# First layer: the carry's scale, bias and tanh move from GpSimd and token layout to one ScalarE activation by feature

### What does this kernel compute?

```python
def reference(...):                       # x: 16 sequences x 256 positions x 128 features
    x = L0_attn_x
    xn = _layernorm(x, axis=-1)
    s = _L0_attn_ref(xn, W, b, ln_w, ln_b)          # below
    g = _silu(_L0_ffn_ref(xn, W_in, b_in, W_out))   # 4 trees, depth 5, fan-out 4: per position and
    x = x + s * g                                   # tree 6 nodes are picked and their rows summed
    ...                                             # second layer, not touched by the change
    return x

def _L0_attn_ref(x, W, b, ln_w, ln_b):
    gates = jnp.einsum('bsd,gd->bsg', x, W) + b
    f, i, o, z_raw = jnp.split(gates, 4, axis=-1)
    f, i, o = jax.nn.sigmoid(f), jax.nn.sigmoid(i), jax.nn.sigmoid(o)
    z = jnp.tanh(z_raw)
    def step(c, fioz_t):
        f_t, i_t, o_t, z_t = fioz_t
        c = f_t * c + i_t * z_t
        h = o_t * jnp.tanh(_layer_norm(c, ln_w, ln_b))     # eps 1e-5
        return (c, h)
    ...                                             # scan over the 256 positions, returns all h
```

### What does the change do?

Seven things change, all in the first layer.

- GpSimd no longer computes; after a few constants it issues gathers alone. The wide copies of the norm's weight and bias are not loaded.
- The sigmoids of the input and forget gate move to VectorE: one operation makes f, and the input gate's (tanh + 1) goes into the product with z, without its half, so the carry is twice the reference's.
- For the doubled carry the norm takes four times the epsilon, from a small tile with an epsilon per column, which the reciprocal root's first operation reads.
- The normalised carry is turned back to feature layout by four TensorE transposes into `tp`, and one ScalarE activation reads it there with the weight and bias as its scale and bias per partition, and takes the tanh. It stands earlier in ScalarE's list, behind `gelu` of level 5, tile 1.
- VectorE multiplies the tanh by the output gate ahead of the wait for the tree's tanh, then that with the silu product; all is turned by TensorE in one.
- After that turn one VectorE operation, in place of two, adds the accumulator to x.
- The waits follow: `tp` is also held for the turned norm, `merged` stands for `acc_read`, and `raised` or `f_turned` frees the buffers that `merged` freed.

```diff
@@ -170,13 +170,10 @@
 RSQRT_OPS = 12
 
 
-def rsqrt(dve, ch, out, v, add, half, bits, a, floor=None):
-
-
-    if floor is None:
-        ch.link(dve.tensor_scalar(half, v, add, 0.5, ALU.add, ALU.mult))
-    else:
-        ch.link(dve.tensor_scalar(half, v, floor, 0.5, ALU.max, ALU.mult))
+def rsqrt(dve, ch, out, v, half_eps, half, bits, a):
+
+
+    ch.link(dve.scalar_tensor_tensor(half, v, 0.5, half_eps, ALU.mult, ALU.add))
     ch.link(dve.tensor_scalar(bits, half.bitcast(I32), 1, None, ALU.logical_shift_right))
     ch.link(dve.tensor_scalar(out.bitcast(I32), bits, -1.0, float(0x5F3759DF - 2 ** 31 - 2 ** 22), ALU.mult, ALU.add))
     for _ in range(3):
...
@@ -241,10 +239,11 @@
         scaled = {L: st(f"scaled{L}", 4) for L in (4, 5)}
         spread = {L: st(f"spread{L}") for L in (4, 5)}
         gate_full, gate_kept = st("gate_full", 4), st("gate_kept", 4)
-        fi_ready, c_ready, c_turned, n_ready = st("fi_ready", 2), st("c_ready"), st("c_turned"), st("n_ready")
-        affine, th_ready, t_ready = st("affine"), st("th_ready"), st("t_ready")
+        c_ready, c_turned, n_ready = st("c_ready"), st("c_turned"), st("n_ready")
+        n_turned, th_ready, t_ready = st("n_turned"), st("th_ready"), st("t_ready")
+        eps_set = ctx.semaphore("eps_set")
         raised, f_turned = st("raised"), st("f_turned")
-        acc_read, merged, xn1_ready = st("acc_read"), st("merged"), st("xn1_ready")
+        merged, xn1_ready = st("merged"), st("xn1_ready")
         m_turned, m_kept = st("m_turned"), st("m_kept")
         z_full, z_kept, z_stored = st("z_full"), st("z_kept"), m["z_stored"]
         pre_early, pre_in, weights_in = ctx.semaphore("pre_early_in"), ctx.semaphore("pre_in"), ctx.semaphore("weights_in")
...
@@ -322,13 +321,12 @@
 
         @block.gpsimd
         def _(pool):
-            ch = Chain(ctx, nc, pool, "l0_pool", 0)
+            for k, eps in enumerate((EPS, 4 * EPS, EPS)):
+                pool.memset(half_eps[:, k * GT:(k + 1) * GT], 0.5 * eps).then_inc(eps_set, 1)
             pool.wait_ge(early, 16 * len(EARLY0))
             pool.tensor_copy(pen16[:], w["pen"][:]).then_inc(consts.sem, 1)
             pool.tensor_scalar(halfb[:], m["cols"][:, COLS["b0"]:COLS["b0"] + 4], 0.5, None, ALU.mult).then_inc(halved.sem, 1)
             pool.memset(m["xT_pad"][:, :, 0:TAPS - 1], 0.0).then_inc(padded.sem, 1)
-            pool.wait_ge(late, 16 * len(LATE0))
-            wide = lambda k: w[k][:].unsqueeze(1).broadcast_to([P, GT, D])
 
             def gather(L, r):
                 if L == 4:
...
@@ -343,22 +341,11 @@
                     pool.indirect_dma_start(rows[L][:, r % SLOTS, p, :], None, a[f"table{L}"],
                                             bass.IndirectOffsetOnAxis(ap=at[:, p:p + 1], axis=0)).then_inc(got[L][r % SLOTS].sem, 16)
 
-            def sigmoids(h):
-                pool.wait_ge(gate_kept.sem, gate_kept.after(h, 3))
-                for z in (gi, gf):
-                    pool.tensor_scalar(z[:], z[:], 0.5, 0.5, ALU.mult, ALU.add).then_inc(fi_ready.sem, 1)
-
-            def scale(h):
-                pool.wait_ge(n_ready.sem, n_ready.after(h))
-                ch.link(pool.tensor_tensor(n_[:], n_[:], wide("lnw0"), ALU.mult))
-                pool.tensor_tensor(n_[:], n_[:], wide("lnb0"), ALU.add).then_inc(affine.sem, 1)
-
             for g in range(NG + 2):
                 if on(g - 1):
                     gather(4, GT * (g - 1) + 2)
                 if on(g - 2):
                     gather(5, GT * (g - 2) + 3)
-                    scale(g - 2)
                 if on(g - 1):
                     gather(4, GT * (g - 1) + 3)
                     gather(5, GT * (g - 1) + 0)
...
@@ -370,8 +357,6 @@
                     gather(4, GT * (g) + 1)
                 if on(g - 1):
                     gather(5, GT * (g - 1) + 2)
-                if on(g):
-                    sigmoids(g)
 
         @block.tensor
         def _(pe):
...
@@ -380,7 +365,7 @@
             def tp_free(kind, h):
                 if held:
                     before, g = held[-1]
-                    s = {"x": xT_ready, "pick": chosen[0], "c": n_ready, "m": m_kept}[before]
+                    s = {"x": xT_ready, "pick": chosen[0], "c": n_ready, "n": th_ready, "m": m_kept}[before]
                     pe.wait_ge(s.sem, s.after(g))
                 held.append((kind, h))
 
...
@@ -397,6 +382,13 @@
                 for j in range(GT):
                     ins = pe.transpose(tp[:, j * P:(j + 1) * P], c[:, j * P:(j + 1) * P], m["ident"][:])
                 ins.then_inc(c_turned.sem, 1)
+
+            def turn_n(h):
+                pe.wait_ge(n_ready.sem, n_ready.after(h))
+                tp_free("n", h)
+                for j in range(GT):
+                    ins = pe.transpose(tp[:, j * P:(j + 1) * P], n_[:, j, :], m["ident"][:])
+                ins.then_inc(n_turned.sem, 1)
 
             def turn_m(h):
                 pe.wait_ge(xn1_ready.sem, xn1_ready.after(h))
...
@@ -532,6 +524,7 @@
                     logits(g - 2, 9)
                     weigh(g - 2, 5)
                 if on(g - 4):
+                    turn_n(g - 4)
                     spread_rows(5, GT * (g - 4) + 1)
                 if on(g - 2):
                     weigh(g - 2, 6)
...
@@ -636,7 +629,7 @@
                 act.wait_ge(gate_full.sem, gate_full.after(h, n + 1))
                 if n == 3:
                     if h >= 3:
-                        act.wait_ge(merged.sem, merged.after(h - 3))
+                        act.wait_ge(raised.sem, raised.after(h - 3))
                     ins = act.activation(go[:, h % 3, :], gate_ps[:], ACT.Tanh, bias=halfb[:, 2:3], scale=0.5)
                 else:
                     if n == 0 and h:
...
@@ -691,15 +684,16 @@
                 act.sem_inc(scaled_rows.sem, 1)
 
             def tanh_n(h):
-                act.wait_ge(affine.sem, affine.after(h))
+                act.wait_ge(n_turned.sem, n_turned.after(h))
                 if h:
-                    act.wait_ge(merged.sem, merged.after(h - 1))
-                act.activation(th[:], n_[:], ACT.Tanh).then_inc(th_ready.sem, 1)
+                    act.wait_ge(raised.sem, raised.after(h - 1))
+                act.activation(ids(th[:]), tp[:], ACT.Tanh, scale=m["cols"][:, COLS["lnw"]:COLS["lnw"] + 1],
+                               bias=m["cols"][:, COLS["lnb"]:COLS["lnb"] + 1]).then_inc(th_ready.sem, 1)
 
             def tanh_f(h):
                 act.wait_ge(spread[5].sem, spread[5].after(h * GT + GT - 1))
                 if h:
-                    act.wait_ge(merged.sem, merged.after(h - 1))
+                    act.wait_ge(f_turned.sem, f_turned.after(h - 1))
                 act.activation(t_[:], acc[h % 2][:], ACT.Tanh, scale=0.5).then_inc(t_ready.sem, 1)
 
             act.wait_ge(early, 16 * len(EARLY0))
...
@@ -730,6 +724,7 @@
                     keep_xT(g)
                 if on(g - 3):
                     gelu(5, GT * (g - 3) + 1)
+                    tanh_n(g - 3)
                 if on(g - 1):
                     gelu_top(g - 1, 8)
                 if on(g - 2):
...
@@ -756,8 +751,6 @@
                     keep_ftop(g - 1)
                 if on(g):
                     gelu_top(g, 1)
-                if on(g - 3):
-                    tanh_n(g - 3)
                 for h in (0, 1) if g == NG + 2 else ():
                     keep_z(h)
                 if on(g - 3):
...
@@ -832,9 +825,9 @@
                 dve.tensor_tensor(idx[5][:, r % SLOTS, :], rel5[:], w["base5"][:], ALU.add).then_inc(idx5_ready.sem, 1)
 
             def scan(h):
-                dve.wait_ge(fi_ready.sem, fi_ready.after(h))
-                dve.wait_ge(gate_kept.sem, gate_kept.after(h, 2))
-                ch.link(dve.tensor_tensor(gz[:], gz[:], gi[:], ALU.mult))
+                dve.wait_ge(gate_kept.sem, gate_kept.after(h, 3))
+                ch.mark(dve.tensor_scalar(gf[:], gf[:], 0.5, 0.5, ALU.mult, ALU.add))
+                ch.link(dve.scalar_tensor_tensor(gz[:], gi[:], 1.0, gz[:], ALU.add, ALU.mult))
                 if h:
                     dve.wait_ge(c_turned.sem, c_turned.after(h - 1))
                 for s in range(SG):
...
@@ -843,9 +836,12 @@
                 ins.then_inc(c_ready.sem, 1)
 
             def raise_f(h):
+                dve.wait_ge(gate_kept.sem, gate_kept.after(h))
+                dve.wait_ge(th_ready.sem, th_ready.after(h))
+                ch.mark(dve.scalar_tensor_tensor(ids(th[:]), go[:, h % 3, :], 1.0, ids(th[:]), ALU.add, ALU.mult))
                 dve.wait_ge(t_ready.sem, t_ready.after(h))
                 ch.link(dve.scalar_tensor_tensor(t_[:], t_[:], 1.0, acc[h % 2][:], ALU.add, ALU.mult))
-                dve.scalar_tensor_tensor(ids(t_[:]), go[:, h % 3, :], 1.0, ids(t_[:]), ALU.add, ALU.mult).then_inc(raised.sem, 1)
+                dve.tensor_tensor(t_[:], t_[:], th[:], ALU.mult).then_inc(raised.sem, 1)
 
             def weigh_taps():
```

(20 more changed lines are left out.)

### What does the profiler show before the change?

The page is one execution under the profiler, slowest core; times in us unless marked ns, Lnnn a source line. Parts: engine busy times, 40 slices in busy tenths (PEclk is TensorE's granted clock), DMA queues, the critical chain, the costliest instruction groups (busy, mean ns, idle before and its releaser), DMA issues.

```text
span 1548.2 us, 31156 instructions
## 1 busy us (share of the span) xinstructions
PE 1310.2 (85%) x9368; PEld 894.1 (58%) x9368; DVE 1263.4 (82%) x4138; ACT 1223.6 (79%) x3366; POOL 945.3 (61%) x1472
## 2 busy tenths in 40 slices
PE   6888888788888766799579999999999999999986
PEld 3555666565666543444246666666666666666665
DVE  3267978879796899368689999999999999899985
ACT  2256869778796978577479989989989989989985
POOL 0326463545546463047788778778778778777752
PEclk9989889988998958699799999999999999999998
DMA  4348685767768696269701101111101111111234
GB/s 112 124 149 308 199 311 190 274 218 270 245 211 310 214 362 240 86 181 294 265 22 34 44 12 44 44 44 34 43 12 44 44 44 34 22 33 44 68 94 112
DMA packets 152391, 210.31 MB, mean 136 GB/s; under 512 B 68256, under 2 KB 105504, under 8 KB 152096
## 3 DMA queue, kind: packets, MB, share of 16 engines
q0 software_dynamic: 36864, 134.76, 25.0%
q1 hardware_dynamic: 114240, 70.93, 16.5%
q10 hardware_dynamic: 1120, 2.64, 0.5%
HBM read 168.97 MB, written 26.74 MB: 126 GB/s over the span
## 4 chain that ended last, share of the span: by engine, by line
PE 23%; ACT 17%; issue 8%; POOL 2%; DVE 1%; ACTq 0%; DVEq 0%; POOLq 0%
ACT lo_s_ps L1793 5%; PE lo_qk_ps L1488 4%; PE lo_h_ps L1599 3%; PE lo_s_ps L1551 3%; PE lo_o_ps L1589 2%; ACT L1882 2%; ACT lo_sq L1775 2%; PE lo_v_ps L1499 2%; ACT prepared_then_rounds L1853 2%; PE lo_h_ps L1611 1%; PE lo_s_ps L1538 1%; ACT prepared_then_rounds L1801 1%; PE lo_o_ps L1521 1%; PE lo_ft_ps L1571 1%; PE lo_o_ps L1571 1%
## 5 line engine op out<-in xcount | busy, mean ns | idle before, releaser
L343 POOL DMA_INDIRECT wide<-in_table,l_idx x128 | 128.0, 1000 | 223.3 <-DVE l_idx L825 132.7
L1793 ACT ACTIVATE lo_s_ps<-lo_s_ps,lo_nmx,lo_rn 128x128 f32<-128x128 f32 x504 | 219.5, 439 | 2.0 <-DVE lo_nmx L2107 1.6
L343 POOL DMA_INDIRECT l_rows<-in_table,l_idx x128 | 124.2, 971 | 92.8 <-DVE l_idx L832 56.5
L1982 POOL TENSOR_TENSOR lo_de_kS<-lo_de_S,lo_de_ops 128x384 f32<-128x384 f32 x128 | 159.2, 1244 | 10.0
L448 PE MATMUL l_S<-pre,l_AT 128*128 128x144 f32 (+3 forms) x832 | 133.2, 313 | 24.7 <-ACT l_AT L657 24.0
L666 ACT ACTIVATE l_rows<-l_rows,l_act 128x128 f32<-128x128 f32 x512 | 153.1, 387 | 1.0
L666 ACT ACTIVATE wide<-wide,l_act 128x128 f32<-128x128 f32 x512 | 153.1, 387 | 1.0
L783 DVE CUSTOM_DVE_ANT_0 wide<-wide,xn_tok 128x128 f32<-128x128 f32 x512 | 147.9, 353 | 7.3 <-DMA wide<-in_table,l_idx 5.2
L783 DVE CUSTOM_DVE_ANT_0 l_rows<-l_rows,xn_tok 128x128 f32<-128x128 f32 x512 | 150.7, 358 | 2.5 <-issue 2.4
L448 PEld LDWEIGHTS l_S<-pre,l_AT 128*128 128x128 f32 (+2 forms) x832 | 120.7, 213 | 53.0 <-ACT l_AT L657 38.8
L424 PE MATMUL l_log<-l_xT,top_in 128*128 128x512 f32 (+1 forms) x192 | 124.9, 743 | 17.9 <-ACT l_AT L657 16.3
(11 more groups left out here) (328 smaller groups left out, 3672.4 us busy)
## 6 DMA issues: line engine op xcount, KB each, us to landing
lo_VE<-lo_V SPq DMA_DIRECT2D x64, 128.0 KB, 2.4
scratch_ops<-prepared_then_rounds SPq DMA_DIRECT2D x4, 1792.0 KB, 7.3
lo_de_ops<-scratch_ops SPq DMA_DIRECT2D x16, 448.0 KB, 4.1
lo_de_qo<-scratch_qo SPq DMA_DIRECT2D x16, 256.0 KB, 4.5
scratch_qo<-prepared_then_rounds SPq DMA_DIRECT2D x7, 512.0 KB, 8.7
x_tok<-in_x SPq DMA_DIRECT2D x8, 256.0 KB, 5.3
wide<-in_table,l_idx POOLq DMA_INDIRECT x128
l_rows<-in_table,l_idx POOLq DMA_INDIRECT x128
```

What stands on the lines that cost most here:

```text
L343: pool.indirect_dma_start(rows[L][:, r % SLOTS, p, :], None, a[f"table{L}"], bass.IndirectOffsetOnAxis(ap=at[:, p:p + 1], axis=0)).then_in ...
L1793: ins = act.activation(here, here, ACT.Exp, scale=rn[:, v % 2, j, 2 * k + e:2 * k + e + 1], bias=nmx[:, j, e, k:k + 1], accum_out=sums[:, ...
L1982: link(pool.tensor_tensor(kS[:], both, by_key(n, U0, 3), ALU.mult))
```

### What were the times without the change?

| what | value |
|---|---|
| time, median of 3 runs | 1495.79 us (1495.1 to 1496.27) |
| profiled execution, span first to last instruction | 1548.2 us |
| mean granted TensorE clock | 0.927 |
| busy over the span: PE, DVE, ACT, POOL | 85%, 82%, 79%, 61% |
| stretch 252 to 300 us, busy of 48.00 us: PE, DVE, ACT, POOL | 38.08, 37.94, 36.07, 31.16 us |
| stretch 300 to 348 us, busy of 48.00 us: PE, DVE, ACT, POOL | 43.34, 37.21, 37.34, 18.48 us |

### What did the forecast say?

The prediction saw no full engine, only engines waiting for one another, most clearly ScalarE for the roots. Chain 10 us plus gathers 2 us minus VectorE's 3 us gave 9 us less: 1487 us, between 1474 and 1498.

### Faster or slower?

The kernel now needs 1.2% less time.

The kernel after took 1478.47 us (1475.86 to 1484.13) against 1496.03 us (1495.1 to 1499.69): a ratio of 0.9881, 95% interval 0.9862 to 0.9901, or 17.6 us less.

A forecast was written before the change was run, and what follows sets the result against it.

The forecast's parts named there:

- the conflict between GpSimd and VectorE: At ScalarE's reciprocal roots: GpSimd's two sigmoids beside them slow and delay five steps, about 1 us a round.
- a delay of the gathers behind them: In GpSimd's list: weight and bias additions stand ahead of level 4's last gather; removing them was counted as 2 us.
- The chain behind TensorE's turn of the tree's product: Multiply, add to x, statistics, roots: 1.7 us a round shorter, 1.2 counted, about 10 us over 8 groups.
- Its one operation less: Between TensorE's turn and ScalarE's roots: one operation of 0.69 us leaves the chain.
- no engine was full where the change acts: VectorE, ScalarE and TensorE each busy three quarters to nine tenths of a round, waiting for one another in fixed orders.
- TensorE's transposes: Four new transposes, about 0.7 us, fall where TensorE waits 0.84 us for ScalarE and goes on waiting after.
- The forget gate's operation: One more VectorE operation in a group, at most 0.69 us; charged 0.4 us a group, 3 us in all.
- The strongest way to the other side: TensorE's later waits eat the chain's gain; VectorE's operation and transpose bank cost about 1 us per group: 1504 us; slower: 0.09.

### Why was the prediction right in direction and range, and half the size?

It forecast 1487 us, 8.8 us less, between 1474 and 1498; measured were 17.6 us less, 1478.47 us. The main cause: GpSimd's arithmetic read SBUF and stopped VectorE's dot products, whose two inputs lie in SBUF too. With GpSimd's four operations (weight, bias, two sigmoids) replaced by fills of zeros, which hold GpSimd at least as long but read nothing, so that their results are left out, the kernel before took 1482.36 us against 1496.32 us: 14.0 us of the gain by this alone, and the dot products' busy time fell from 306.9 to 284.3 us. The other 3.6 us are within the noise of the two comparisons. With arithmetic that reads SBUF put back into the kernel after, without use for its result, the time was 1494.94 us and the dot products' busy time 308.5 us. TensorE's granted clock does not explain the gain: an execution of the kernel before with a mean clock of 0.950 took 1493.91 us, one of the kernel after with 0.944 took 1478.64 us.

- The step that failed was the size of the conflict between GpSimd and VectorE. The prediction saw it only at the reciprocal roots and put it at about 1 us a round. In a second profile of the kernel before the roots' steps took 166 ns on average, in the kernel after 167 ns: in that execution the term is nothing. The conflict lay in the dot products, where one of 0.34 us took 2.03 us and the next 1.40 us beside the weight and bias; the first profile has it too, with 1.73 and 1.40 us in the round that the prediction read.
- The weight and bias were counted as a delay of the gathers behind them, 2 us. With GpSimd held 7.3 us per group by fills without reads the kernel after took 1480.98 us in place of 1478.26: the late list cost 2.7 us there, within the noise, which does not contradict the 2 us. With arithmetic that reads SBUF in the same places it took 1494.94 us: the larger cost of the same operations was left out.
- The chain behind TensorE's turn of the tree's product, to which the prediction gave 10 us, gave little. Its one operation less, put back alone, made 1480.96 us of 1478.26 us, 2.7 us, within the noise of both, and ScalarE's wait for the roots at the chain's end was 18.8 us in the whole layer before and 19.6 us after.
- So the direction came right partly by luck: the terms that the sum counted measured 2.7 us for the operation and 2.7 us for the gathers, both within the noise, and nothing for the roots, and the gain came from a cost of the same GpSimd operations that the sum did not hold.
- That no engine was full where the change acts was half right. 27.7 us of useless VectorE operations among the dot products cost 17.5 us: 63% of VectorE's time there is on the path. By that share the dot products' 21.6 us are worth 13.6 us, an estimate, close to the 14.0 us measured without the reads.
- TensorE's transposes cost nothing visible in the round shown, as forecast: they took 0.60 us and TensorE still waited 0.25 us for ScalarE behind them. No run took them by themselves. The forget gate's operation took 0.44 us, 3.5 us over eight groups, close to the 3 us charged.
- The strongest way to the other side, 1504 us through the shared transpose bank and VectorE's extra operation, did not come.

### What carries over to other kernels?

When GpSimd computes beside a VectorE that is nearly always busy, look at the longest instance of each VectorE group, not at its mean alone: 367 ns on average hid instances of 2.03 us. Price an operation taken off GpSimd first by what VectorE runs beside it: where VectorE's operations have two inputs in SBUF, at about its own duration on VectorE (2.5 us of weight and bias cost 2.7 us in the group shown, while the sigmoids, with few dot products beside them, cost 1.5 us in all eight groups), times the share of VectorE's time that reaches the end (63% here), and only then as a delay of what follows in GpSimd's list. And once one engine is relieved, read its largest remaining wait: moving four transposes ahead in TensorE's list gave about 9 us more.

### What did the runs show of the hardware?

- The conflict depends on what GpSimd does, not on how long: beside 128x128 multiplications and additions, which read two inputs, a dot product took 0.59 to 0.61 us, beside operations of that size that read one 0.45 us, beside fills of zeros 0.34 us.
- It goes both ways. With the sigmoids alone left on GpSimd, the one of the forget gate took 1.61 us beside a VectorE mask operation with two inputs, and 0.64 us was the one before it; the mask operation took 1.64 us, and 1.22 us on average in the kernel after:

```profile
311.82 0.64 POOL L347 TENSOR_SCALAR l_gi<-l_gi 128x512 f32<-128x512 f32 x1
311.91 1.64 DVE L822 SCALAR_TENSOR_TENSOR l_mask<-l_rel,iota 128x1024 bf16<-128x1024 f32 x1
312.41 1.61 POOL L347 TENSOR_SCALAR l_gf<-l_gf 128x512 f32<-128x512 f32 x1
```

- A gather's issue touches VectorE too, a little. In the kernel after a dot product that ran as a gather started took 0.42 us in place of 0.34:

```profile
261.94 0.42 DVE L776 CUSTOM_DVE_ANT_0 l_rows<-l_rows,xn_tok 128x128 f32<-128x128 f32 x1
262.03 0.94 POOL L341 DMA_INDIRECT wide<-in_table,l_idx  x1 [0.30 <-issue]
262.29 0.34 DVE L776 CUSTOM_DVE_ANT_0 l_rows<-l_rows,xn_tok 128x128 f32<-128x128 f32 x1
```
